# The first layer norm in two batches of tile pairs: one beside the embedding, one in the round trip of the first position scores

## The diff under test

Pairs 0 to 3 (tiles 0 to 7, which need only the first two of four embedding groups) are transposed to rows, measured and normalised among the embedding's matmuls. The text matmuls move ahead of the fifth of the eight embedding products, the attention's weight products ahead of the last two. Pairs 4 to 8 are done behind the first q and k projections and the first position scores: the steps -1 to 3 of the attention's pipeline are written out by hand with the second batch between them, and the pipeline's loop starts at step 4. The rows are normalised in a buffer for all pairs (`xr`) instead of two (`z`); PSUM banks, and the places of `wproj`, `posb` and `runp`, change accordingly. All four parts of the ternary rounding that ran in steps 0 to 3 run ahead of step 4 on VectorE, now among the second batch.

```diff
-PARTS = (HALVES, tuple((t, min(t + 2, TILES)) for t in range(0, TILES, 2)), HALVES, HALVES)
+EARLY = 4
+PARTS = (((0, 2 * EARLY), (2 * EARLY, TILES)), tuple((t, min(t + 2, TILES)) for t in range(0, TILES, 2)), HALVES,
+         HALVES)
...
+        xr = [moe_w[:, u // 4 * WE + u % 4 * 2 * D:u // 4 * WE + (u % 4 + 1) * 2 * D] for u in range(LN_STEPS)]
...
-        def batches(part, order):
-            for s in range(-1, B + LAG + 1):
+        def chunks(u):
+            return -(-min(256 * (u + 1), NTOK) // (NTOK // EG))
+        def emb_ps(m):
+            return ps[:, m % 4 if m < 2 * C else m % 2, 0:EGN]
+        def batches(part, order, lo=SCORE_LAG):
+            for s in range(lo, B + LAG + 1):
...
-            ln_rstd_all(0)
+            ln_rstd_part(0, 0)
+            ln_rstd_part(0, 1)
...
-            batches({"sub": subtract_max, "weights": weight_sums, "quant": quant_scales, "taps": tap_diagonals},
-                    [("sub", SCORE_LAG), ("weights", 0), ("quant", 0), ("taps", 0)])
+            weight_sums(2)
+            batches({"sub": subtract_max, "quant": quant_scales, "taps": tap_diagonals},
+                    [("sub", SCORE_LAG), ("quant", 0), ("taps", SCORE_LAG)])
...
-                c, half = m // 2, m % 2
+                c, half = m % 2, m // 2
+            def evac_rows(u):
+                act.wait_ge(ln_tokps, u + 1)
+                act.activation(xr[u][:, 0:pairs(u) * D], ps[:, 6 + u % 2, 0:pairs(u) * D],
+                               ACT.Copy).then_inc(ln_tok, 1)
+            def evac_normed(u):
+                act.wait_ge(ln_zT, u + 1)
+                w = pairs(u) * P
+                for c in range(C):
+                    ins = act.activation(yT[:, c, u * 2 * P:u * 2 * P + w], ps[:, 4 + u % 2, c * w:(c + 1) * w],
+                                         ACT.Identity, bias=beta[:, c:c + 1], scale=gamma[:, c:c + 1])
+                ins.then_inc(ln_out, 1)
+            act.wait_ge(ld_ln, 32)
+            for u in range(EARLY):
+                evac_rows(u)
+            act.wait_ge(at_wvops, 1)
+            for k in range(C):
+                act.activation(wvo[:, k], ps[:, 2 + k, 0:D], ACT.Copy).then_inc(at_wvo, 1)
+            for u in range(EARLY):
+                evac_normed(u)
...
-            act.wait_ge(ld_ln, 32)
-            act.wait_ge(emb_out, EG * C)
-            evac_tok(0)
-            for k in range(C):
-                act.wait_ge(at_wvops, k + 1)
-                act.activation(wvo[:, k], ps[:, 4 + k, 0:D], ACT.Copy).then_inc(at_wvo, 1)
-            evac_zT(0)
...
+            evac_q([("q", 0, 0), ("q", 0, 1)])
+            evac_pos(0)
+            evac_pos(1)
+            evac_pos(2)
+            evac_q([("q", 1, 0)])
+            for u in range(EARLY, LN_STEPS):
+                evac_rows(u)
+            evac_q([("q", 1, 1)])
+            evac_pos(3)
+            for u in range(EARLY, LN_STEPS):
+                evac_normed(u)
...
-            for g in range(EG):
-                for c in range(C):
-                    m = g * C + c
-                    dve.wait_ge(emb_mm, m + 1)
-                    nb = B // EG
-                    dst = hT[:, c].rearrange("p (b s) -> p b s", s=S)[:, g * nb:(g + 1) * nb, 0:S_IMG]
-                    dve.tensor_tensor(dst, ps[:, m % 4, 0:EGN].rearrange("p (b s) -> p b s", s=S_IMG),
-                                      posb[:, c:c + 1, :].to_broadcast([P, nb, S_IMG]),
-                                      ALU.add).then_inc(emb_out, 1)
+            def embedded(m):
+                g, c = m // C, m % C
+                dve.wait_ge(emb_mm, m + 1)
+                nb = B // EG
+                dst = hT[:, c].rearrange("p (b s) -> p b s", s=S)[:, g * nb:(g + 1) * nb, 0:S_IMG]
+                dve.tensor_tensor(dst, emb_ps(m).rearrange("p (b s) -> p b s", s=S_IMG),
+                                  posb[:, c:c + 1, :].to_broadcast([P, nb, S_IMG]),
+                                  ALU.add).then_inc(emb_out, 1)
+            for m in range(2 * C):
+                embedded(m)
...
-            gather_stats(0)
-            normalise(0)
+            def row_stats(u):
+                dve.wait_ge(ln_tok, u + 1)
+                for m in range(pairs(u)):
+                    t = 2 * u + m
+                    ins = dve.bn_stats(bn[:, t * 6:(t + 1) * 6], xr[u][:, m * D:(m + 1) * D])
+                ins.then_inc(ln_bn, 1)
+            def row_normalise(u):
+                for m in range(pairs(u)):
+                    t = 2 * u + m
+                    x = xr[u][:, m * D:(m + 1) * D]
+                    ins = dve.tensor_scalar(x, x, mean[:, t:t + 1], rstd[:, t:t + 1], ALU.subtract, ALU.mult)
+                ins.then_inc(ln_z, 1)
+            embedded(2 * C)
+            for u in range(EARLY):
+                row_stats(u)
+            moments(0, 0)
+            embedded(2 * C + 1)
+            dve.wait_ge(ln_rstd, 1)
+            for u in range(EARLY):
+                row_normalise(u)
+            embedded(3 * C)
+            embedded(3 * C + 1)
-            dve.wait_ge(at_wvops, C + 1)
+            dve.wait_ge(at_wvo, C)
-                dve.tensor_tensor(bo_v[:, c:c + 1], ps[:, 6, c:c + 1], bo0[:, c:c + 1], ALU.add)
+                dve.tensor_tensor(bo_v[:, c:c + 1], ps[:, 3, D + c:D + c + 1], bo0[:, c:c + 1], ALU.add)
...
+            evac_ko([("k", 0, 0), ("k", 0, 1)])
+            for u in range(EARLY, LN_STEPS):
+                row_stats(u)
+            moments(0, 1)
+            ternary_part(0)
+            dve.wait_ge(ln_rstd, 2)
+            for u in range(EARLY, LN_STEPS):
+                row_normalise(u)
+            for part in range(1, SCORE_LAG):
+                ternary_part(part)
...
+            def embed(m):
+                g, c = m // C, m % C
+                if c == 0:
+                    pe.wait_ge(ld_patch[g], 16)
+                wait(pe, emb_out, m - 1 if g == EG - 1 else m - 3)
+                for k in range(KP):
+                    ins = pe.matmul(emb_ps(m), wproj[:, k, c * P:(c + 1) * P],
+                                    patches[:, g, k], start=(k == 0), stop=(k == KP - 1))
+                ins.then_inc(emb_mm, 1)
+            def rows(u):
+                pe.wait_ge(emb_out, C * chunks(u))
+                pe.wait_ge(txt_out, 4)
+                wait(pe, ln_tok, u - 1)
+                for m in range(pairs(u)):
+                    t = 2 * u + m
+                    for c in range(C):
+                        ins = pe.transpose(ps[:, 6 + u % 2, m * D + c * P:m * D + (c + 1) * P],
+                                           hT[:, c, t * P:(t + 1) * P], ident[:, :])
+                ins.then_inc(ln_tokps, 1)
+            def normed(u):
+                pe.wait_ge(ln_z, u + 1)
+                wait(pe, ln_out, u - 1)
+                n = pairs(u)
+                for c in range(C):
+                    for m in range(n):
+                        lo = c * n * P + m * P
+                        ins = pe.transpose(ps[:, 4 + u % 2, lo:lo + P], xr[u][:, m * D + c * P:m * D + (c + 1) * P],
+                                           ident[:, :])
+                ins.then_inc(ln_zT, 1)
-            for g in range(EG):
-                pe.wait_ge(ld_patch[g], 16)
-                for c in range(C):
-                    m = g * C + c
-                    wait(pe, emb_out, m - 3)
-                    for k in range(KP):
-                        ins = pe.matmul(ps[:, m % 4, 0:EGN], wproj[:, k, c * P:(c + 1) * P],
-                                        patches[:, g, k], start=(k == 0), stop=(k == KP - 1))
-                    ins.then_inc(emb_mm, 1)
+            for m in range(2 * C):
+                embed(m)
-                c, half = m // 2, m % 2
+                c, half = m % 2, m // 2
+            embed(2 * C)
+            pe.wait_ge(consts, 10)
+            for u in range(EARLY):
+                rows(u)
+            embed(2 * C + 1)
-            pe.wait_ge(txt_out, 4)
+            pe.wait_ge(ld_at, 160)
+            pe.wait_ge(emb_out, 2 * C)
+            for k in range(C):
+                pe.matmul(ps[:, 2 + k, 0:D], wv_bd[:, :], wo[:, k * D:(k + 1) * D], start=True, stop=True)
+            for c in range(C):
+                for k in range(C):
+                    ins = pe.matmul(ps[:, 3, D + c:D + c + 1], wo[:, k * D + c * P:k * D + (c + 1) * P], bv0[:, 0:1],
+                                    start=(k == 0), stop=(k == C - 1))
+            ins.then_inc(at_wvops, 1)
+            embed(3 * C)
+            embed(3 * C + 1)
+            pe.wait_ge(at_pbd, 2)
+            for u in range(EARLY):
+                normed(u)
...
-            pe.wait_ge(consts, 10)
-            pe.wait_ge(emb_out, EG * C)
-            to_tokens(0, *range(LN_STEPS))
-            pe.wait_ge(ld_at, 160)
-            pe.wait_ge(at_pbd, 2)
-            for k in range(C):
-                pe.matmul(ps[:, 4 + k, 0:D], wv_bd[:, :], wo[:, k * D:(k + 1) * D],
-                          start=True, stop=True).then_inc(at_wvops, 1)
```

(38 more changed lines are left out.)

## The program it belongs to

```python
h = concat([patches @ W_proj.T + b_proj + pos_emb, table[position(tokens)]], axis=1)  # 32 x 68 x 256
xn = (h - mean(h)) / sqrt(var(h) + 1e-5) * gamma + beta
q, k, v = xn_heads @ Wq + bq, xn_heads @ Wk + bk, xn_heads @ Wv + bv
content = (q + u_bias) @ k.T
pos_score = rel_shift((q + v_bias) @ (pe @ Wp).T)
attn = softmax((content + pos_score) / sqrt(256))
h = h + (attn @ v) @ Wo + bo
# the feed-forward uses weights rounded to -1, 0, 1 by their mean magnitude
```

## Baseline

| What | Value |
|---|---|
| median of 3 runs | 750.25 us (746.77 to 751.15) |
| the profiled execution | 752.41 us, its span 750.7 us |
| busy shares of the span | TensorE 82%, VectorE 52%, ScalarE 34%, GpSimd 19% |
| granted clock, 30 to 40 us | 1.00 (TensorE busy 10.00 of 10.00 us) |
| granted clock, 40 to 50 us | 0.66 (TensorE busy 9.17 of 10.00 us) |
| granted clock, 70 to 80 us | 0.50 (TensorE busy 6.76 of 10.00 us) |
| granted clock, 100 to 110 us | 1.00 (TensorE busy 9.42 of 10.00 us) |

### Profiler output for the unedited kernel

One profiled execution on the slowest core, in us unless ns is written; L12 is line 12 of the kernel. 1 busy time (PEld: TensorE's weight loads), 2 busy tenths in 40 slices (PEclk: granted clock), 3 DMA queues, 4 the chain that ended last, 5 costly groups with the idle time before them and its releaser, 6 DMA issues.

```text
span 750.7 us, 11483 instructions
## 1 busy us (share of the span) xinstructions
PE 619.0 (82%) x3952; PEld 494.6 (66%) x3952; DVE 391.0 (52%) x926; ACT 251.6 (34%) x565; POOL 146.0 (19%) x192
## 2 busy tenths in 40 slices
PE   3987689888898798999897579969029999999991
PEld 2753367666676676777675446659029999999991
DVE  5344665777877749888875832252302222222224
ACT  0045255445553455555443321133002212112120
POOL 2020243333222312111111200020530000000075
PEclk9975689999998979999988877765559999999997
DMA  9600233332322103500000070000535555455534
GB/s 345 227 0 1 44 60 58 61 58 54 56 56 45 29 1 154 197 1 1 0 1 1 0 297 40 0 0 1 188 119 196 165 196 186 165 197 165 196 113 160
DMA packets 55334, 71.95 MB, mean 96 GB/s; under 512 B 39900, under 2 KB 47742, under 8 KB 50016
## 3 DMA queue, kind: packets, MB, share of 16 engines
q1 hardware_dynamic: 53000, 65.22, 28.0%
q0 software_dynamic: 1920, 5.51, 2.2%
q10 hardware_dynamic: 360, 0.52, 0.2%
HBM read 52.54 MB, written 18.70 MB: 95 GB/s over the span
## 4 chain that ended last, share of the span: by engine, by line
PE 60%; DVE 18%; issue 8%; POOL 6%; ACT 3%; DMA 3%; SPq 0%; DVEq 0%; POOLq 0%; ACTq 0%
PE ps L1887 10%; PE ps L1898 9%; PE ps L1595 4%; DVE tm L1150 4%; PE ps L1681 4%; PE ps L1493 4%; PE ps L1587 3%; PE ps L1555 2%; POOL hT L719 2%; POOL sorted_rows L706 2%; PE ps L1616 2%; PE ps L1612 2%; PE ps L1849 2%; PE ps L1774 2%; PE ps L1767 2%
## 5 line engine op out<-in xcount | busy, mean ns | idle before, releaser
L1887 PEld LDWEIGHTS ps<-yT,moe_w 128*128 128x128 f32 x768 | 91.7, 196 | 2.8 <-issue 1.7
L1887 PE MATMUL ps<-yT,moe_w 128*128 128x128 f32 x768 | 92.1, 279 | 1.1 <-ACT yT L960 1.1
L1898 PE MATMUL ps<-moe_w,yT 128*128 x384 | 86.7, 379 | 0.0
L1898 PEld LDWEIGHTS ps<-moe_w,yT 128*128 128x128 f32 x384 | 71.2, 190 | 8.7
L1681 PE MATMUL ps<-tm,moe_w 128*128 128x272 f32 x288 | 74.7, 407 | 0.8 <-DVE tm L1220 0.8
L1450 DVE TENSOR_SCALAR yT<-ps,yT 128x128 f32<-128x128 f32 x96 | 27.0, 344 | 88.5 <-PE ps L1887 88.5
L960 ACT ACTIVATE yT<-ps 128x256 f32<-128x256 f32 x24 | 9.2, 383 | 167.3 <-PE ps L1876 167.3
L1681 PEld LDWEIGHTS ps<-tm,moe_w 128*128 128x128 f32 x288 | 55.3, 197 | 12.6 <-DVE tm L1220 1.2
L640 POOL TENSOR_TENSOR moe_w<-moe_w 68x544 f32<-68x544 f32 x32 | 38.6, 1205 | 99.8 <-DVE moe_w L1134 99.8
L719 POOL DMA_INDIRECT hT<-sorted_out,posu x17 | 16.1, 949 | 165.3 <-DMA sorted_out<-yT 160.4
L1459 DVE TENSOR_TENSOR yT<-ps,wi 128x256 f32<-128x256 f32 x24 | 10.2, 424 | 63.9 <-PE ps L1898 63.9
(11 more groups left out here) (217 smaller groups left out, 1157.4 us busy)
## 6 DMA issues: line engine op xcount, KB each, us to landing
moe_w<-in_moe_w SPq DMA_DIRECT2D x32, 1024.0 KB, 4.8
shift<-moe_w SPq DMA_DIRECT2D x32, 146.6 KB
moe_w<-shift SPq DMA_DIRECT2D x32, 144.5 KB
moe_w<-in_patches SPq DMA_DIRECT2D x4, 864.0 KB, 12.1
sorted_rows<-moe_w SPq DMA_DIRECT2D x3, 1024.0 KB, 8.1
sorted_out<-moe_w SPq DMA_DIRECT2D x3, 1024.0 KB, 11.4
yT<-sorted_rows SPq DMA_DIRECT2D x24, 128.0 KB, 2.2
sorted_out<-yT SPq DMA_DIRECT2D x24, 128.0 KB, 1.7
```

What stands on the lines that cost most here:

```text
L1887: ins = pe.matmul(ps[:, 2 * (i % 2) + j // 4, j % 4 * P:(j % 4 + 1) * P], w1[i % W1_BUFS][:, c * FF + j * P:c * FF + (j + 1) * P], xT[i % ...
L1898: ins = pe.matmul(ps[:, 4 + i % 2, 0:D], hid[i % 2][:, j], moe_w[:, bass.ds(e * WE + C * FF + j * D, D)], start=(j == 0), stop=(j == FJ - 1))
```

## On the chip

New time over old: 0.9895, so faster.

The changed kernel takes 742.04 us (median of 20 runs, 736.90 to 748.13), the kernel before 750.75 us (20 runs, 744.19 to 753.51). The ratio is 0.9895 with a 95% interval of 0.9870 to 0.9919, which is 7.9 us less (6.1 to 9.8).

What follows compares the result with a forecast made beforehand. A dependence chain with no engine full: first key evacuation near 59.3 us, then 17.9 us of VectorE work and about 4.5 of waits put the first add near 81.7, 6.6 us earlier, hence 743.6 us, range 739 to 749.

Steps and rivals of the forecast that it cites:

- VectorE's first score add: Where VectorE first adds position scores: forecast near 81.7 us, 6.6 us earlier, with the work from there on unchanged.
- The step that failed: At VectorE's first position-score add: a 5.10 us wait for scores from DRAM, whose round trip leaving 14 to 20 us earlier hides.
- The path that the prediction named: From the first key evacuation, near 59.3 us, VectorE is the limit: 17.9 us of work and about 4.5 us of waits.
- Row transposes and weight products among the embedding: On TensorE, among embedding and text products: 5 us estimated for the row transposes and weight products standing there.
- First q projection: Start of attention's first projection on TensorE: estimated near 51.5 us instead of 65.60.
- The first four pairs transposed back: On TensorE, ahead of attention's first q projection: 4.6 us estimated for four pairs transposed back.
- Waits of VectorE from the first key evacuation to the add: On VectorE before the first score add: about 4.5 us of waits for projections, transposes and reciprocal roots.
- Nine tiles of statistics and nine of normalising: On VectorE behind the first key evacuation: 415 and 412 ns for each tile, 7.5 us in all.
- The way to the other side: Transposes cost TensorE its clock: the last two embedding groups take 6.6 us more, weight products 2 us more, about 752 us.

## Review

### Why the prediction was right

- **The size.** 6.6 us less were forecast, 743.6 us; measured are 7.9 us less (6.1 to 9.8) by the ratio and 742.04 us in the median. The estimate rested on VectorE's first score add (position scores added to content scores) and took all work behind it as unchanged: the add was forecast near 81.7 us and measured at 78.33, against 88.27 and 85.20 us in two executions of the kernel before. The lead at the add is thus 9.9 or 6.9 us, by the execution it is taken from, and the changed kernel's span is 6.1 or 5.4 us shorter. That the forecast time came within 1.6 us of the measured median is in part luck, since the add came 3.4 us earlier than forecast and the lead was not kept in full. The range of 739 to 749 us holds the time. 53% stood on a time within 1% and 40% on faster by more; the ratio lies at that border, its interval on both sides.
- **The main cause, as the runs showed it.** Two things: the first sequence's position scores no longer keep VectorE waiting (5.10 us in one execution of the kernel before, 5.12 in another, at the first score add), and four of the nine steps of the first layer norm stand beside the embedding. With nothing changed in the kernel before but the order of the first projections and position products, the wait for the transfer was gone and the ratio was 0.9928 (0.9874 to 0.9981), 5.4 us less by it and 3.2 us less in the medians. With neither batch moved and the rest of the change kept, the kernel was 4.2 us under the kernel before (1.5 to 6.8), which isn't apart from the order alone. With the first batch moved as well it was 741.09 us instead of 744.76, and its ratio to the kernel before, 0.9909, isn't apart from the changed kernel's 0.9895.
- **The step that failed: what the wait was.** The scores are written to DRAM and read back shifted, and the prediction took the 5.10 us for the length of this round trip, to be hidden by an earlier start and the second batch. It came from the order of TensorE's first products, and 3.3 us of it from what that order does to a queue. The scores left 18.2 us earlier (55.77 instead of 73.92 us), inside the 14 to 20 that were forecast. But before, the read back of sequence 0 stood in SyncE's queue behind the write of sequence 1, which waited for a position product that TensorE had put behind three projections. With only the order changed in the kernel before, the read back left 4.5 us after the first write instead of 7.8, the first write left 6.2 us after attention's first q projection instead of 8.3, the wait for the transfer was gone, and the stretch from that projection to the first add fell from 22.7 us (22.1 in a second execution) to 19.8. The path that the prediction named, with VectorE as the limit once the scores are in time, held: in the changed kernel no wait of VectorE between the first key evacuation and the add is for a transfer.
- **What that says of the second batch.** Put back ahead of attention's projections, with the first batch left beside the embedding, it moved the first add by 2.3 us and the time not measurably (741.09 us). With the first batch behind the embedding and the second in the round trip the interval shows no gain over the kernel before (ratio 0.9977, 0.9938 to 1.0016; 3.4 us less in the medians). The first add came 42.1 us after the embedding's last products there, and 37.6 us with both batches together behind the embedding, since each batch then waits alone for its transposes, its statistics and its reciprocal roots; that this is the reason is argued from one trace of each, and in the time the two aren't apart. The second batch's place is one of two ways to hide the transfers: with the old order of products and both batches moved the scores were in time as well, and the ratio was 0.9894 (0.9830 to 0.9957). What the old order costs without the second batch in its place, but with the first beside the embedding, was not run.
- **The terms.** Row transposes and weight products among the embedding: 5 us estimated, 5.0 measured on the chain (33.39 to 35.78 and 38.70 to 41.28 us). First q projection: 51.5 estimated, 50.22 measured. The first four pairs transposed back: 4.6 estimated, 3.2 measured (47.04 to 50.22 us), which is most of the 1.3 us by which that projection came sooner than estimated. Waits of VectorE from the first key evacuation to the add: 4.5 estimated for projections, transposes and reciprocal roots, 4.5 measured, but that they agree is luck: 0.82 and 2.27 us were for projections and row copies, 1.41 for GpSimd's sums in the ternary rounding, and none for the roots, which a ternary part on VectorE hid. Nine tiles of statistics and nine of normalising: 7.5 us from the mean of one instruction, 6.1 measured, since neighbours overlap. Where instructions stand in a row, the busy time of the group is what adds up and not the mean of one; the rows of before had it (17 of each, 6.0 and 6.2 us).
- **The way to the other side** was that the transposes cost TensorE its clock while embedding products are left, with a quarter of the embedding's 26.28 us then taking twice as long. A quarter is the last two of eight products, but three (36 of 96 matmuls) stood behind the first transposes, by which the same reckoning gives 9.9 us and not 6.6. The loss didn't come: the 36 took 9.2 us, 0.25 us each. The granted clock was 1.00 from 40 to 60 us and 0.95 from 60 to 70, where it was 0.70 and 0.67 before. Not only the last embedding products ran at 2.4 GHz, but also the first projections and position products (1.15 us for one of these, 2.05 before). The clock fell behind them: 0.54 from 70 to 80 us.
- **What was given back.** In the profiled executions a lead of 9.6 us at the start of the feed-forward was 6.2 at its end. The granted clock was 0.89 in the middle of it (330 to 390 us) instead of 0.94 to 1.00. The kernel before itself took 160.6 and 163.2 us for that stage in two executions, and the variants 157.4 to 160.6; against the second of these executions the lead was 6.2 us at the start and 5.5 at the end. So one pair of traces can't tell this from variation.

The Trainium skill, Perfetto Trace Analysis, section Optimization Strategy, advises to look for the gaps on the engine that limits a stretch, find the semaphore and the instruction that ends each, and make that start sooner. The trace agrees: the gap of 5.10 us at the first add was ended by a transfer, and what made that transfer start sooner was the place of the first two position products on TensorE, further up the chain. The Trainium skill, DMA: Bandwidth & Descriptors, section Two DMAs through the same engine are not ordered, has the issuing engine wait for the first transfer's semaphore before it issues one that depends on it. This kernel does so: in the changed kernel the read back leaves 5.4 us after its write, when that has landed. The trace adds what another wait costs there: a write that waited for TensorE held back the read back behind it in program order, until 81.75 us, 7.8 us after its own write had left (4.5 with the order alone changed).

### What to carry to other kernels

A wait that the profile puts down to a transfer is first to be split into the transfer and the time until it was issued: the issuing queue's own timeline shows which request stood ahead of it, and reordering the product that this request waits for can be cheaper than rebuilding the work that is to hide the wait (here 5.4 of 7.9 us by the ratios, with wide intervals). Work moved beside a phase that another engine fills can pay (here 3.7 us in the medians for four pairs of a layer norm); cutting a stage in two and leaving both halves on the path can cost more than leaving it whole (here 42.1 us to the first add instead of 37.6, in one trace each). When several parts of one change are aimed at the same wait, undo them one at a time and together, since each alone may look as if it did nothing or everything. A sum that goes to one event in a trace is to be checked against a second trace of the same kernel: here the event itself moved by 3.1 us.

### What was not expected of the hardware

The granted clock of one stretch differs between two executions of one kernel. From 40 to 60 us (busy us of TensorE first and, behind GpSimd's, the clock), before, before again and after:

```profile
40.00:60.00 20.00, 16.13 (x71) 11.42 (x70) 11.36 (x40) 11.36 (x23) 5.26 (x8) 0.70 0.00 0
```

```profile
40.00:60.00 20.00, 14.88 (x81) 10.64 (x79) 13.09 (x45) 13.37 (x28) 5.52 (x8) 0.85 0.00 0
```

```profile
40.00:60.00 20.00, 14.91 (x71) 10.08 (x69) 7.49 (x22) 7.96 (x18) 0.41 (x3) 1.00 0.05 9
```

The stretch that was busy longest had the lowest clock; a matmul is also longer at the lower clock (four matmuls of a position product took 2.05 us in the kernel before and 1.15 in the changed one), so the busy time is no measure of the work done. The same kernel was granted 0.70 and 0.85 in the same stretch of two executions, and its first q came 2.5 us earlier at 0.85. Times of one execution in stretches between the two clock levels are good to a few us only. The wait for the transfer at the first add was the same to 0.02 us; at the fourth and fifth adds VectorE waited 1.21 and 1.44 us for transfers in the second execution of the kernel before, and for none in the first.
